# Two chunks to a statistic, and a diagonal of reciprocal deviations in place of the normalised copy

## The chip, the cores and the metric

The kernel is one launch on the eight cores of a Trainium2 chip. Its time is the device time of the slowest core, in microseconds. Three runs of the kernel before gave 1955.14, 1966.18 and 1970.78, so the median is 1966.18. The trace shown below is of a fourth execution, which took 1962.29, on its slowest core, number 1.

## The reference, cut to what matters

A sequence of 8192 rows of 512 features goes through two layers, each with a layer norm on its input, a layer norm on its output and a residual. The first is a state space layer whose input projection is what the change touches:

```python
def _layernorm(x, axis=-1, eps=1e-05):
    m = jnp.mean(x, axis=axis, keepdims=True)
    v = jnp.var(x, axis=axis, keepdims=True)
    return (x - m) / jnp.sqrt(v + eps)
...
x_in = x @ in_W.T + in_b
u = jnp.swapaxes(x_in, 1, 2)
...
dtA = A * dt[:, None].astype(jnp.complex64)
K = jnp.exp(dtA[:, :, None] * jnp.arange(Lseq, dtype=jnp.float32))
Ceff = Cc * (jnp.exp(dtA) - 1.0) / A
k = 2.0 * jnp.einsum('hn,hnl->hl', Ceff, K).real
```

Here `x` of the projection is already `_layernorm(x)`. The kernel `k` is convolved with `u` over the whole sequence; then come a gated linear unit, an output projection, and a second layer whose weights are mixed from eight experts. None of that is touched.

## The kernel before, in words

Each of the eight cores projects the whole sequence for itself. The function `project_and_powers` (line 74) cuts the 8192 rows into 64 chunks of 128 and runs the five engines beside each other, ordered by semaphores. Two works are woven together in it.

**The projection**, chunk by chunk. A step `s` of each engine does one part for several chunks at different stages. Engines run their own instructions in program order, so the order within a step matters:

- SyncE loads chunk c into a ring of four `x_t` buffers.
- ScalarE, in one step: the sum of chunk s+4 (`total`, L576, an identity whose accumulator is read out), the high half `xn_hi` of the transposed chunk s+1 (L584), the copy of the finished `u` of chunk s-1 out of PSUM (L590), the squares of chunk s+3 with the mean as bias (L598), and the normalised rows `xn` of chunk s+2 (L607).
- VectorE, in one step: `shift` of chunk s+2, which is minus the mean times the reciprocal deviation (L320), the low half `xn_lo` of chunk s+1 (L326), `minus_mean` of chunk s+4 (L335) and `var` of chunk s+3 (L341). The statistics are columns of 128x1.
- GpSimd raises `var` to the power -1/2 (L672), giving `rstd`.
- TensorE, in one step: four transposes of `xn` of chunk s+1 into `tp` (L286), then for chunk s the bias (L296) and twelve matmuls of 128x512 (the function `three_pass`, L69: high by high, low by high and high by low) into `up`, a ring of two.

`u` lies in SBUF as 128 rows of 512 features by 64 chunks, so the elements of one chunk lie 64 apart.

**The state space setup and the powers.** VectorE's first work is a chain of small instructions that makes the exponentials and weights of the state space layer, in buffers that alias `pw`, as does the staged W (`w_stage`). After each share of that chain it calls `chunk()`, which does one step of the projection. When the chain ends, VectorE begins fourteen rounds of powers. A round has two halves, and each half comes behind one step of the projection. The first half begins with a copy into a `pw` buffer (L179) that waits for the save of two rounds before; the last multiplication of a round is shared with ScalarE, which scales eight blocks (`scale_top`, L210), and VectorE adds them (L219, L220). SyncE then saves the round with eight transfers (L263), in its queue between the loads of x. Which load a save stands behind is set by `late`, which counts from the steps that the setup has taken. GpSimd has four rounds of its own. The function ends at a barrier, and the convolution begins behind it with loads of the powers.

The step loop of ScalarE and the barrier are plain:

```python
for s in range(-4, max(CH + 1, done[0] + 2 * ROUNDS + 1)):
    step(s)
    b, half = round_at(s)
    if half == 0 and 1 <= b <= ROUNDS:
        scale_top(act, b - 1)
```

## Time and profile before

| what | value |
|---|---|
| median of three runs | 1966.18 us (1955.14 to 1970.78) |
| the profiled execution | 1962.29 us |
| its span on core 1 | 1960.5 us, and 1.8 us around it |
| busy, of the span: TensorE, VectorE, ScalarE, GpSimd | 83%, 63%, 46%, 27% |
| the first transposes, the rounds of powers, the first load of the convolution | from 27.7, 163.34 and 365.25 us |

All times below are from the start of the span. PE is TensorE, DVE is VectorE, ACT is ScalarE, POOL is GpSimd, SPq is SyncE's queue of transfers. A row of the timeline gives the start, the duration, the engine and line, the output and the inputs by their names in the program, the shape, and in brackets the idle time of that engine before it and what ended it. Statistics all lie in one tensor and are shown as `columns`; the squares and sums are shown by the scratch output `passed_on`. Neighbouring instructions of one kind are drawn together, with their count behind an x; durations of instructions that overlap on one engine add up to more than the time that passes.

### The profile page before, as it was taken

The page shows a single profiled execution, that of the slowest core. Times are in us where ns is not written, and L with a number is a line of the kernel's source. Part 1 is how long each engine was busy: PE and PEld are TensorE (multiplying, and loading weights), DVE is VectorE, ACT ScalarE, POOL GpSimd, SP SyncE. Part 2 cuts the span into 40 slices and gives each one's busy share as a digit, 9 for nine tenths or more (in the row PEclk, how much of TensorE's full clock was granted, in tenths as well). Part 3 has the DMA queues.
Part 4 walks back from the last instruction along what each step waited for, and adds up shares of the span by engine and source line. Part 5 has one row for each costly group of instructions (what it writes and reads, how often), then busy time and mean ns, then how long its engine had stood idle before and what let it go on. Part 6 is the DMA issues. An engine that isn't in the chain of part 4 may idle for free. (4 is left out here: it accounts for less than half of the span.)

```text
span 1960.5 us, 28826 instructions; the slowest of 8 cores (1930.8 to 1960.5 us)
## 1 busy us (share of the span) xinstructions
PE 1625.9 (83%) x9603; PEld 1229.6 (63%) x9603; DVE 1244.3 (63%) x3251; ACT 896.6 (46%) x1988; POOL 528.2 (27%) x669
## 2 busy tenths in 40 slices
PE   3997667566889999947999999999999995287887
PEld 3775545344555555536777777777777773166665
DVE  4887778279162620046667666677677763899985
ACT  5997667355766655442333333333333321132212
POOL 1323445300000000004433333334444441122213
PEclk9999777787887655568999999999999997588988
DMA  3222655566888887789755555555555411799991
GB/s 84 73 71 75 133 115 118 141 149 138 203 206 201 215 195 179 165 205 192 182 130 129 129 129 129 129 129 129 129 129 124 116 46 43 235 304 303 323 323 62
DMA packets 261843, 304.61 MB, mean 155 GB/s; under 512 B 18808, under 2 KB 179832, under 8 KB 261696
## 3 DMA queue, kind: packets, MB, share of 16 engines
q1 hardware_dynamic: 223472, 282.13, 56.7%
q10 hardware_dynamic: 37072, 18.28, 3.2%
q0 software_dynamic: 1152, 2.36, 0.5%
q8 instruction: 77, 1.26, 0.3%
q14 instruction: 70, 0.57, 0.1%
HBM read 266.53 MB, written 103.28 MB: 189 GB/s over the span
## 5 line engine op out<-in xcount | busy, mean ns | idle before, releaser
L1395 POOL TENSOR_TENSOR rstdc<-varc,minus_half 128x1 f32<-128x1 f32 x192 | 153.3, 799 | 885.5 <-DVE varc L1259 885.5
L69 PE MATMUL zp<-g_hi,gw_hi 128*128 128x512 f32 x512 | 208.3, 407 | 28.4 <-DVE gw_lo L1358 24.4
L69 PE MATMUL zp<-g_hi,gw_lo 128*128 128x512 f32 x512 | 204.1, 399 | 0.0
L69 PE MATMUL zp<-g_lo,gw_hi 128*128 128x512 f32 x512 | 204.1, 399 | 0.0
L833 PE MATMUL yp<-pg_out,carry 128*128 128x128 f32 x512 | 174.8, 436 | 29.2 <-ACT carry L910 29.2
L1739 DVE SCALAR_TENSOR_TENSOR mixed<-expert,gate,mixed 128x1024 f32<-128x1024 f32 x112 | 167.1, 1492 | 8.5 <-DMA expert<-tw_d 1.7
L833 PEld LDWEIGHTS yp<-pg_out,carry 128*128 128x128 f32 x512 | 109.8, 266 | 98.2 <-issue 67.3
L910 ACT ACTIVATE carry<-states 32x126 f32<-32x126 f32 x512 | 157.7, 308 | 24.2 <-DVE states L975 17.0
L1204 ACT ACTIVATE hp<-hp,gate_bias 128x512 f32<-128x512 f32 x64 | 42.4, 662 | 253.9 <-PE hp L69 253.9
L968 DVE TENSOR_TENSOR scan_a<-scan_same,states 128x64 f32<-128x64 f32 x248 | 55.7, 225 | 159.0 <-ACT states L867 150.6
L828 PE MATMUL yp<-taps,u 128*64 128x128 f32 x1024 | 152.9, 390 | 0.0
L1180 ACT ACTIVATE work<-zp,half_bias 128x512 f32<-128x512 f32 x64 | 43.9, 686 | 198.4 <-PE zp L69 198.4
L69 PEld LDWEIGHTS zp<-g_hi,gw_hi 128*128 128x128 f32 x512 | 97.8, 191 | 50.3 <-DVE gw_lo L1358 24.7
L286 PE MATMUL tp<-ident,xn 128*128 128x128 f32 x256 | 46.9, 312 | 89.4 <-ACT xn L607 89.0
L1325 DVE SCALAR_TENSOR_TENSOR work<-work 128x512 f32<-128x512 f32 x64 | 44.2, 691 | 111.4 <-ACT work L1182 111.4
L69 PEld LDWEIGHTS zp<-g_hi,gw_lo 128*128 128x128 f32 x512 | 97.5, 190 | 23.3
L69 PEld LDWEIGHTS zp<-g_lo,gw_hi 128*128 128x128 f32 x512 | 97.9, 191 | 21.4
L69 PE MATMUL up<-w_hi,xn_hi 128*128 128x512 f32 x256 | 109.6, 428 | 0.0
L69 PE MATMUL up<-w_lo,xn_hi 128*128 128x512 f32 x256 | 108.5, 424 | 0.0
L69 PE MATMUL up<-w_hi,xn_lo 128*128 128x512 f32 x256 | 107.6, 420 | 0.0
L69 PE MATMUL hp<-x_hi,gt_hi 128*128 128x512 f32 x256 | 101.9, 398 | 4.5 <-ACT hp L1204 3.1
L672 POOL TENSOR_TENSOR columns<-columns,minus_half 128x1 f32<-128x1 f32 x64 | 54.4, 850 | 188.5 <-DVE columns L341 188.1
(260 smaller groups left out, 4047.5 us busy)
## 6 DMA issues: line engine op xcount, KB each, us to landing
expert<-tw_d SPq DMA_DIRECT2D x128, 512.0 KB, 6.0
taps<-kernel_d SPq DMA_DIRECT2D x128, 256.0 KB, 5.5
tw_d<-in_TW1T SPq DMA_DIRECT2D x64, 512.0 KB, 11.3
tw_d<-in_TW2T SPq DMA_DIRECT2D x64, 512.0 KB, 12.9
x_t<-in_x_rev SPq DMA_DIRECT2D x64, 256.0 KB, 2.9
pg_in<-powers_d SPq DMA_DIRECT2D x128, 128.0 KB, 5.1
pg_out<-powers_d SPq DMA_DIRECT2D x128, 128.0 KB, 4.3
y_d<-y_s ACTq DMA_DIRECT2D x64, 256.0 KB, 5.0
```

The costliest lines, as they stand in the source:

```text
L69: done = nc.tensor.matmul(out_, a, b, start=(first and k == 0 and m == 0), stop=(last and k == pairs - 1 and m == 2))
L286: last = nc.tensor.transpose(tp[:, c % 2, k * P:(k + 1) * P], xn[:, c % 2, k * P:(k + 1) * P], ident[:, :])
L672: nc.gpsimd.tensor_tensor(rstd[:, i], var[:, i], minus_half[:, :], ALU.pow).then_inc(rstd_ready, 1)
L828: nc.tensor.matmul(yp[CH * h:CH * h + CH, n % YR, j, pair], u[:, g * Q + q, :], taps[:, r, q], start=True, stop=False, skip_group_check=True)
L833: last = nc.tensor.matmul(yp[:, n % YR, j, pair], carry[:, n % CR, pair].rearrange("p h c j -> p j (h c)")[:, j], pg_out[:, r, pair], star ...
L910: last = nc.scalar.activation(carry[to:to + N, n % CR, q // 2, q % 2, 1:CH], states[N * q:N * q + N, b % XR, 1:CH, m, g:g + PAIR], ACT.Copy)
L968: nc.vector.tensor_tensor(scan_a[:, :, :], same, S[:, c], ALU.mult).then_inc(scan_op, 1)
L1180: nc.scalar.activation(th[:, m % 2], zp[:, m % 2, 1], ACT.Tanh, bias=half_bias[:, o:o + 1], scale=0.5).then_inc(th_ready, 1)
L1204: nc.scalar.activation(hp[:, :], hp[:, :], ACT.Relu, bias=gate_bias[:, o:o + 1], scale=1.0, accum_out=gate_sum[:, o, b:b + 1]).then_inc(h_ ...
L1325: nc.vector.scalar_tensor_tensor(za[:, m % 2], th[:, m % 2], 1.0, za[:, m % 2], ALU.add, ALU.mult).then_inc(v_ready, 1)
L1395: nc.gpsimd.tensor_tensor(rstdc[:, which, i], varc[:, which, i], s.minus_half[:, :], ALU.pow).then_inc(root[which], 1)
L1739: nc.vector.scalar_tensor_tensor(mixed[:, p % 2], expert[:, a % RING], gate[:, e:e + 1], base_w[:, :] if e == 0 else mixed[:, p % 2], ALU. ...
```

## The change

The layer norm is taken apart in another way. The mean is taken out of W: TensorE multiplies the staged W by a matrix of 1/512 (`averager`), which gives the mean over the input features in every row, and VectorE subtracts it. The reciprocal deviation is put on a diagonal: ScalarE scales the identity by `rstd` into `spread` (128x128), and instead of transposing normalised rows TensorE multiplies the raw rows `x_t` by `spread` in float32, which transposes and scales at once. `xn` and `shift` are gone. The mean, the variance and the power are taken for two chunks in one instruction, at every second step. `u` is copied for two chunks at a time from a ring of three in PSUM; where the pair wraps round the ring, in two instructions. The sum of a chunk is taken one step earlier, and `x_t` has six buffers, freed by the turning matmuls.

```diff
-        x_t = sb("x_t", [P, 4, D])
-        xn = sb("xn", [P, 2, D])
+        XT = 6
+        x_t = sb("x_t", [P, XT, D])
+        spread = sb("spread", [P, 2, P])
...
-        columns = sb("columns", [P, 6, 4, 1])
-        total, minus_mean, squares, var, rstd, shift = (columns[:, i] for i in range(6))
+        columns = sb("columns", [P, 5, 4, 1])
+        total, minus_mean, squares, var, rstd = (columns[:, i] for i in range(5))
+        averager = spread[:, 1]
...
-        up = ps("up", [P, 2, 512])
+        UR = 3
+        up = ps("up", [P, UR, 512])
...
+        first_p = up[:, (CH - 3) % UR, 0:G // QUADS]
...
-        first_p = ps("first_p", [P, G // QUADS])
...
-                pe.wait_ge(ident_step, 2)
+                pe.wait_ge(averager_set, 1)
+                pe.wait_ge(w_loaded, 16)
+                for k in range(KD):
+                    last = nc.tensor.matmul(up[:, 1, :], averager, w_stage[:, k], start=(k == 0), stop=(k == KD - 1))
+                last.then_inc(w_mean_ready, 1)
                 pe.wait_ge(w_split, 2)
 
                 def step(s):
                     c = s + 1
                     if 0 <= c < CH:
 
-                        pe.wait_ge(xn_ready, c + 1)
+                        pe.wait_ge(spread_ready, c + 1)
                         if c >= 2:
                             pe.wait_ge(lo_ready, c - 1)
                         for k in range(KD):
-                            last = nc.tensor.transpose(tp[:, c % 2, k * P:(k + 1) * P],
-                                                       xn[:, c % 2, k * P:(k + 1) * P], ident[:, :])
+                            last = nc.tensor.matmul(tp[:, c % 2, k * P:(k + 1) * P],
+                                                    x_t[:, c % XT, k * P:(k + 1) * P], spread[:, c % 2],
+                                                    start=True, stop=True)
                         last.then_inc(tp_ready, 1)
                     if 0 <= s < CH:
 
                         pe.wait_ge(lo_ready, s + 1)
-                        if s >= 2:
-                            pe.wait_ge(u_stored, s - 1)
+                        if s >= UR:
+                            pe.wait_ge(u_stored, (s - UR) // 2 + 1)
                         if s == 0:
                             pe.wait_ge(bias_split, 3)
-                        nc.tensor.matmul(up[:, s % 2, :], ones_rows[:, :], bias_rows[:, :], start=True, stop=False)
-                        three_pass(nc, up[:, s % 2, :], KD,
+                        nc.tensor.matmul(up[:, s % UR, :], ones_rows[:, :], bias_rows[:, :], start=True, stop=False)
+                        three_pass(nc, up[:, s % UR, :], KD,
...
+                pe.wait_ge(u_stored, CH // 2 - 1)
...
-                    c = s + 2
-                    if 0 <= c < CH:
-
-                        dve.wait_ge(rstd_ready, c + 1)
-                        i = c % 4
-                        nc.vector.tensor_tensor(shift[:, i], minus_mean[:, i], rstd[:, i],
-                                                ALU.mult).then_inc(shift_ready, 1)
...
-                    c = s + 4
-                    if 0 <= c < CH:
+                    c = s + 5
+                    if 0 <= c < CH and c % 2:
 
                         dve.wait_ge(total_ready, c + 1)
-                        i = c % 4
-                        nc.vector.tensor_scalar(minus_mean[:, i], total[:, i], -1.0 / D, None,
+                        both = slice(c % 4 - 1, c % 4 + 1)
+                        nc.vector.tensor_scalar(minus_mean[:, both], total[:, both], -1.0 / D, None,
                                                 ALU.mult).then_inc(mean_ready, 1)
                     c = s + 3
-                    if 0 <= c < CH:
+                    if 0 <= c < CH and c % 2:
                         dve.wait_ge(squares_ready, c + 1)
-                        i = c % 4
-                        nc.vector.tensor_scalar(var[:, i], squares[:, i], 1.0 / D, EPS, ALU.mult,
+                        both = slice(c % 4 - 1, c % 4 + 1)
+                        nc.vector.tensor_scalar(var[:, both], squares[:, both], 1.0 / D, EPS, ALU.mult,
                                                 ALU.add).then_inc(var_ready, 1)
 
-                done[0] = -4
+                done[0] = -5
+                dve.wait_ge(w_mean_ready, 1)
+                nc.vector.tensor_tensor(w_stage, w_stage, up[:, 1, :].unsqueeze(1).to_broadcast([P, KD, D]),
+                                        ALU.subtract).then_inc(w_centred, 1)
...
-                act.wait_ge(w_loaded, 16)
+                act.wait_ge(w_centred, 1)
...
-                    c = s + 4
+                    c = s + 5
                     if 0 <= c < CH:
 
                         i = c % 4
-                        act.wait_ge(x_loaded[i], 16 * (c // 4) + 16)
+                        act.wait_ge(x_loaded[c % XT], 16 * (c // XT) + 16)
                         if c >= 1:
                             act.wait_ge(total_ready, c)
-                        if c >= 2:
-                            act.wait_ge(squares_ready, c - 1)
+                        if c >= 3:
+                            act.wait_ge(squares_ready, c - 2)
                         hold(act, act_passed)
-                        nc.scalar.activation(passed_on[:, :], x_t[:, i], ACT.Identity, bias=0.0,
+                        nc.scalar.activation(passed_on[:, :], x_t[:, c % XT], ACT.Identity, bias=0.0,
...
-                    if 0 <= c < CH:
+                    if 0 <= c < CH and c % 2:
 
                         act.wait_ge(u_ready, c + 1)
-                        nc.scalar.activation(u[:, :, c], up[:, c % 2, :], ACT.Copy).then_inc(u_stored, 1)
+                        first, second = (c - 1) % UR, c % UR
+                        if second > first:
+                            nc.scalar.activation(u[:, :, c - 1:c + 1], up[:, first:second + 1].rearrange("p c d -> p d c"),
+                                                 ACT.Copy).then_inc(u_stored, 1)
+                        else:
+                            nc.scalar.activation(u[:, :, c - 1], up[:, first], ACT.Copy)
+                            nc.scalar.activation(u[:, :, c], up[:, second], ACT.Copy).then_inc(u_stored, 1)
                     c = s + 3
                     if 0 <= c < CH:
 
-                        act.wait_ge(mean_ready, c + 1)
-                        act.wait_ge(total_ready, min(c + 2, CH))
+                        act.wait_ge(mean_ready, c // 2 + 1)
+                        act.wait_ge(total_ready, min(c + 3, CH))
                         hold(act, act_passed)
                         i = c % 4
-                        nc.scalar.activation(passed_on[:, :], x_t[:, i], ACT.Square, bias=minus_mean[:, i],
+                        nc.scalar.activation(passed_on[:, :], x_t[:, c % XT], ACT.Square, bias=minus_mean[:, i],
                                              scale=1.0, accum_out=squares[:, i]).then_inc(squares_ready, 1)
                     c = s + 2
                     if 0 <= c < CH:
 
-                        act.wait_ge(shift_ready, c + 1)
+                        act.wait_ge(rstd_ready, c // 2 + 1)
+                        if c == 0:
+                            act.wait_ge(ident_step, 2)
                         if c >= 2:
                             act.wait_ge(tp_ready, c - 1)
                         i = c % 4
-                        nc.scalar.activation(xn[:, c % 2], x_t[:, i], ACT.Identity, bias=shift[:, i],
-                                             scale=rstd[:, i]).then_inc(xn_ready, 1)
-
-                for s in range(-4, max(CH + 1, done[0] + 2 * ROUNDS + 1)):
+                        nc.scalar.activation(spread[:, c % 2], ident[:, :], ACT.Identity, bias=0.0,
+                                             scale=rstd[:, i]).then_inc(spread_ready, 1)
+
+                for s in range(-5, max(CH + 1, done[0] + 2 * ROUNDS + 1)):
...
-                    if s >= 4:
-                        sp.wait_ge(xn_ready, s - 3)
-                    sp.dma_start(x_t[:, s % 4, :], x_rev[ds(s, 1)].rearrange("a p d -> (a p) d")
-                                 ).then_inc(x_loaded[s % 4], 16)
+                    if s >= XT:
+                        sp.wait_ge(tp_ready, s - XT + 1)
+                    sp.dma_start(x_t[:, s % XT, :], x_rev[ds(s, 1)].rearrange("a p d -> (a p) d")
+                                 ).then_inc(x_loaded[s % XT], 16)
 
                 def save_round(b):
                     sp.wait_ge(pw_top, 2 * (b + 1))
                     save(sp, ds(b * GB, GB), pw[:, b % 2], pw_saved[b % 2])
 
 
-                late = done[0] + 8
+                late = done[0] + 10
...
+                nc.gpsimd.memset(averager, 1.0 / D).then_inc(averager_set, 1)
...
-                    if 0 <= c < CH:
-
-                        pool.wait_ge(var_ready, c + 1)
-                        i = c % 4
-                        nc.gpsimd.tensor_tensor(rstd[:, i], var[:, i], minus_half[:, :],
+                    if 0 <= c < CH and c % 2:
+
+                        pool.wait_ge(var_ready, c // 2 + 1)
+                        both = slice(c % 4 - 1, c % 4 + 1)
+                        nc.gpsimd.tensor_tensor(rstd[:, both, 0], var[:, both, 0], minus_half[:, :].to_broadcast([P, 2]),
```

The order of ScalarE, before: two steps in the steady part of the setup. `passed_on,columns<-x_t` is the sum, `passed_on,columns<-x_t,columns` the squares.

```order
L576 ACTIVATE passed_on,columns<-x_t 128x512 [waits squares_ready,x_loaded2,total_ready]
L584 ACTIVATE xn_hi<-tp 128x512 [waits u_ready,tp_ready]
L590 ACTIVATE u<-up 128x512 [waits u_ready]
L598 ACTIVATE passed_on,columns<-x_t,columns 128x512 [waits mean_ready,total_ready]
L607 ACTIVATE xn<-x_t,columns 128x512 [waits tp_ready,shift_ready]
L576 ACTIVATE passed_on,columns<-x_t 128x512 [waits squares_ready,x_loaded3,total_ready]
L584 ACTIVATE xn_hi<-tp 128x512 [waits u_ready,tp_ready]
L590 ACTIVATE u<-up 128x512 [waits u_ready]
L598 ACTIVATE passed_on,columns<-x_t,columns 128x512 [waits mean_ready,total_ready]
L607 ACTIVATE xn<-x_t,columns 128x512 [waits tp_ready,shift_ready]
```

And of the change, an even step and an odd one:

```order
L581 ACTIVATE passed_on,columns<-x_t 128x512 [waits squares_ready,x_loaded5,total_ready]
L589 ACTIVATE xn_hi<-tp 128x512 [waits u_ready,tp_ready]
L597 ACTIVATE u<-up 128x512x2 [waits u_ready]
L609 ACTIVATE passed_on,columns<-x_t,columns 128x512 [waits mean_ready,total_ready]
L620 ACTIVATE spread<-ident,columns 128x128 [waits tp_ready,rstd_ready]
L581 ACTIVATE passed_on,columns<-x_t 128x512 [waits squares_ready,x_loaded0,total_ready]
L589 ACTIVATE xn_hi<-tp 128x512 [waits u_ready,tp_ready]
L609 ACTIVATE passed_on,columns<-x_t,columns 128x512 [waits mean_ready,total_ready]
L620 ACTIVATE spread<-ident,columns 128x128 [waits tp_ready,rstd_ready]
```

The wait for `shift_ready`, a product of VectorE, has become one for `rstd_ready`, GpSimd's result, and one copy of u serves two steps.

The order of VectorE, before, in one step and the setup chain behind it (`pw_tmp` and `pw` hold the chain's values):

```order
L320 TENSOR_TENSOR columns<-columns 128x1 [waits rstd_ready,setup_step]
L326 TENSOR_TENSOR xn_lo<-tp,xn_hi 128x512 [waits hi_ready]
L335 TENSOR_SCALAR columns<-columns 128x1 [waits total_ready]
L341 TENSOR_SCALAR columns<-columns 128x1 [waits squares_ready]
L417 TENSOR_SCALAR pw_tmp<-pw_tmp 128x128
L418 TENSOR_TENSOR pw<-pw_tmp 128x128 [waits setup_step]
```

And of the change, from an even step over the chain to the odd one:

```order
L328 TENSOR_TENSOR xn_lo<-tp,xn_hi 128x512 [waits hi_ready,setup_step]
L337 TENSOR_SCALAR columns<-columns 128x2 [waits total_ready]
L343 TENSOR_SCALAR columns<-columns 128x2 [waits squares_ready]
L421 TENSOR_SCALAR pw_tmp<-pw_tmp 128x128
L422 TENSOR_SCALAR pw_tmp<-pw_tmp 128x128 [waits setup_step]
L423 TENSOR_TENSOR pw<-pw_tmp 128x128 [waits setup_step]
L420 TENSOR_SCALAR pw_tmp<-pw 128x128 [waits setup_step]
L421 TENSOR_SCALAR pw_tmp<-pw_tmp 128x128 [waits setup_step]
L422 TENSOR_SCALAR pw_tmp<-pw_tmp 128x128 [waits setup_step]
L423 TENSOR_TENSOR pw<-pw_tmp 128x128 [waits setup_step]
L328 TENSOR_TENSOR xn_lo<-tp,xn_hi 128x512 [waits hi_ready,setup_step]
```

The shift is gone, and the mean and the variance stand in every second step, two columns wide.

## Rows read from the trace of the kernel before

**Rows 1.** VectorE's waits, 163 to 365 us: what waits, for what; total us, times, longest.

```profile
DVE pw L179 <- DMA powers_d<-pw: 31.5, 12, 3.7
DVE columns L320 <- POOL columns L672: 2.4, 1, 2.4
```

**Rows 2.** Timeline of SyncE and VectorE, one round: start, us, instruction, [idle before <-releaser].

```profile
253.43 4.20 SPq L263 DMA_DIRECT2D powers_d<-pw  x8
...
260.53 0.73 DVE L179 COPY pw<-kept 128x8 f32<-128x8 f32 x2 [2.29 <-DMA powers_d<-pw]
...
266.70 4.16 SPq L263 DMA_DIRECT2D powers_d<-pw  x8
```

**Rows 3.** Windows: length, busy us of PE, PEld, DVE, ACT, POOL, clock, DMA share, GB/s.

```profile
100.00:120.00 20.00, 20.00 (x95) 15.19 (x93) 17.19 (x34) 19.32 (x39) 6.95 (x6) 1.00 0.25 77
1674.00:1675.00 1.00, 1.00 (x2) 0.00 (x0) 1.00 (x2) 0.00 (x0) 0.00 (x0) 0.50 0.92 172
```

**Rows 4.** Timeline of all engines around 102 us, one chunk.

```profile
99.68 1.09 ACT L590 ACTIVATE u<-up 128x512 f32<-128x512 f32 x1
...
100.55 0.70 ACT L598 ACTIVATE passed_on<-x_t,columns 128x512 f32<-128x512 f32 x1
...
101.17 0.20 ACT L598 ACTIVATION_READ_ACCUMULATOR passed_on<-x_t,columns 128x1 f32 x1
...
101.40 0.15 DVE L341 TENSOR_SCALAR columns<-columns 128x1 f32<-128x1 f32 x1 [0.76 <-ACT passed_on L598]
...
101.63 1.46 POOL L672 TENSOR_TENSOR columns<-columns,minus_half 128x1 f32<-128x1 f32 x1 [2.71 <-DVE columns L341]
101.74 0.39 PE L69 MATMUL up<-w_hi,xn_lo 128*128 128x512 f32 x1
...
102.12 0.66 PE L286 MATMUL tp<-ident,xn 128*128 128x128 f32 x4
...
102.53 0.48 PE L296 MATMUL up<-bias_rows,ones_rows 128*128 128x512 f32 x1
...
102.81 0.60 ACT L584 ACTIVATE xn_hi<-tp 128x512 fp32r<-128x512 f32 x1
...
103.31 1.08 ACT L590 ACTIVATE u<-up 128x512 f32<-128x512 f32 x1
```

**Rows 5.** Timeline of VectorE and TensorE from the start to the rounds.

```profile
14.26 0.29 DVE L368 TENSOR_SCALAR pw_tmp<-pw_tmp 128x256 f32<-128x256 f32 x1 [14.26 <-DMA skip<-in_D_skip]
...
20.82 2.29 DVE L389 TENSOR_TENSOR w_lo<-pw,w_hi 128x2048 fp32r<-128x2048 f32 x1
...
30.84 1.12 PE L286 MATMUL tp<-ident,xn 128*128 128x128 f32 x4 [2.09 <-ACT xn L607]
...
36.31 0.60 PE L286 MATMUL tp<-ident,xn 128*128 128x128 f32 x4
...
163.26 0.15 DVE L341 TENSOR_SCALAR columns<-columns 128x1 f32<-128x1 f32 x1 [0.84 <-ACT passed_on L598]
```

**Rows 6.** Timeline of TensorE, float32 products of later stages.

```profile
621.73 0.50 PE L833 MATMUL yp<-pg_out,carry 128*128 128x128 f32 x2
622.17 0.44 PE L828 MATMUL yp<-taps,u 128*64 128x128 f32 x4
...
1673.45 2.04 PE L1537 MATMUL banks<-tb,gate_T 8*128 8x512 f32 x2 [4.60 <-DMA tb<-in_Tb]
```

**Rows 7.** Instruction groups of ScalarE: shapes, count, busy us, mean ns, idle before.

```profile
L210 ACT ACTIVATE top_tmp<-pw,w_pow 128x128 f32<-128x128 f32 x112 | 33.7, 357 | 6.7 <-DVE pw L193 6.7
```

**Rows 8.** GpSimd's power, 20 to 180 us: shortest, median, longest ns, first and last start.

```profile
L672 POOL TENSOR_TENSOR columns<-columns,minus_half x41: 547/613/1818, 25.2 to 175.3; 128x1 f32<-128x1 f32 x41
```

**Rows 9.** DMA issues, first 20 us: count, KB each, us to landing.

```profile
pw<-in_in_WT SPq DMA_DIRECT2D x1, 1024.0 KB, 8.7
```

**Rows 10.** Timeline of TensorE, the transposes behind two gaps.

```profile
175.36 1.11 PE L286 MATMUL tp<-ident,xn 128*128 128x128 f32 x4 [2.92 <-ACT xn L607]
...
182.23 0.66 PE L286 MATMUL tp<-ident,xn 128*128 128x128 f32 x4 [1.78 <-ACT xn L607]
```

12 lines of the change are left out of this document (6 added, 6 removed).

## The prediction

> **What bounds the kernel now.** I read the waits first, from the end backwards. VectorE's waits from 163 to 365 us [rows 1] show what paces the fourteen rounds of powers: twelve times it waits for a save of powers to land, 31.5 us together. The timeline of one round [rows 2] shows the cycle: SyncE issues eight saves at 253.43, VectorE can refill that buffer at 260.53 after 2.29 us of waiting, and the next eight saves go out at 266.70, so this round lasts 13.27 us. Whatever happens to the projection inside a round is hidden as long as two chunks need less than that. The convolution begins when the last save has landed, so what moves the start of the rounds moves the end of the kernel.
>
> The stage before the rounds is another matter. Twenty microseconds of it, from 100 to 120 [rows 3], have ScalarE busy for 19.32 and TensorE for 20.00, VectorE for 17.19. Seen closely [rows 4], one chunk is a loop through ScalarE and TensorE: transposes at 102.12, high half at 102.81, copy of u at 103.31, then the square, and the normalisation behind it releases the next transposes. From VectorE's `var` at 101.40 [rows 4] to the last one before the rounds at 163.26 [rows 5] there are 17 steps, 61.86 us or **3.64 us a chunk**. The right thing to notice is what is *not* in that loop: the reciprocal deviation. In [rows 4] `var` ends at 101.55, GpSimd's power runs from 101.63 to 103.09, and VectorE uses it only in its next step. Its 1.46 us cost nothing.
>
> **The change part by part.** One chunk's work on TensorE is **3.50 us** at full clock: its last matmul starts at 101.74 and gives way after some 0.23 (0.39 is shown, but they overlap), at 101.97; its transposes came 3.64 before those of 102.12 [rows 4], at 98.48.
>
> *The diagonal in place of the transposes.* Four transposes take 0.41 (102.12 to the bias matmul at 102.53) [rows 4]. The nearest row to four 128x128 float32 products is L833: two of them in 0.44 (621.73 to 622.17) [rows 6], so four take 0.88, **0.47 more**. The other bound is L1537 [rows 6]: two 512-column float32 products in 2.04 at a granted clock of 0.50 [rows 3], so 0.13 for 128 columns at full clock, four 0.51, 0.10 more. I take L833: same shape, same type, same clock. The Trainium skill, "FP8 and Floating Point Precision", TensorE Precision Notes, says that true FP32 takes four passes through the array; by it a product of 128 columns is an estimated 0.21 us at 2.4 GHz, which agrees with L833's 0.22 and not with 0.13, and the sum by it is the one below.
>
> *ScalarE's own work.* The normalisation of 512 columns goes and a 128-column `spread` comes: the nearest row is L210, 0.357 [rows 7]. The copy of u comes every second step, for two chunks. A single one now holds the queue for 0.87 (99.68 to 100.55) where the high half, of as many elements, holds it for 0.50 (102.81 to 103.31) [rows 4]; u is written in single elements far apart, and now in pairs. So a pair lies between 1.0 (twice 0.50) and 1.74 (twice 0.87). Every third pair wraps round the ring of three and is copied as two, 1.74 for sure. I take 1.0 for the others, because the writes are half as many for the elements: 1.25 on average. By work alone ScalarE would then need less than TensorE.
>
> *The wait that appears.* `spread` of an even chunk c stands right behind the square of chunk c+1 in ScalarE's order, and needs the deviation of the *pair* (c, c+1), so of the square just issued. What had a step of slack is now on the loop, once in two chunks. In an even step, from the start of its turning matmuls: 0.69 to the high half [rows 4] and 0.47 for the dearer products; 0.50 to the copy; 1.25 for the copy; 0.82 for the square with its accumulator (100.55 to 101.17 and 0.20); 0.03 and 0.15 for `var`; 0.08 to GpSimd, all [rows 4]; the power; 0.36 for `spread`; and 0.05 each, as the hops just named, from GpSimd and to TensorE. The power takes 0.547 at its shortest [rows 8] and 1.46 where it runs beside a long VectorE instruction, as in [rows 4]; VectorE goes on with such work after `var` here too, so I take the middle, 1.0, and 0.05 for a second column: 1.05. The sum is **5.50 us**. TensorE has 3.97 of work in it (3.50 + 0.47), so it idles about 1.5.
>
> In an odd step the pair's deviation is long there: ScalarE's 0.69 + 0.47 + 0.50 + 0.82 + 0.36 is below TensorE's **3.97**, which decides. A pair of chunks takes 9.47 against 7.28 now.
>
> *The start.* VectorE's first setup instruction runs at 14.26 [rows 5]. Now W minus its mean comes before it: W lands 8.7 us after its issue in the first microsecond [rows 9], at some 9.4; then four 512-column float32 products at a cold clock, 1.0 each by L1537 or 1.76 by L833 at half clock, then 2.29 on VectorE (L389 at 20.82, the same shape [rows 5]). That ends at 15.8 to 18.8, 1.5 to 4.5 later than 14.26; no row has this form at this clock, so I take the middle, 3. ScalarE's split of W, which now waits for it, follows in time for the subtraction at 20.82, itself moved by the 3. The turning of chunk 1, at 30.84 now [rows 5], comes at about 34.2 (0.4 for the first power, of two columns behind two squares).
>
> *The sum.* The changed kernel's setup ends with the `var` of step 34, an even one. From 34.2: a first pair of 6.0 + 4.0 (TensorE is still slow, as in the 5.47 from 30.84 to 36.31 [rows 5], and 0.5 more), sixteen pairs of 9.47, and 3.9 from the last turning to the end of `var`: 199.6. Against 163.4 now (163.26 + 0.15 [rows 5]) that is **+36.2**. The 2.4 us that VectorE waits for GpSimd in the rounds [rows 1] go with the shift: -2.4. Then TensorE's clock: after a gap of 2.92 the four transposes took 1.11, the clock at its lower level, 1.2 GHz; after one of 1.78 they took 0.66, the upper [rows 10]. My gap is 1.5, but some 2.5 where a pair copied singly meets a power of 1.46. I count two in seventeen, each 1.8 (5.47 against 3.64): +3.7. In the rounds two chunks take 9.47 and the eight scaled copies 2.9 (8 x 0.357 [rows 7]), of which the odd step hides about half: some 11 to 12, below 13.27, so nothing more. The ring of six, the larger ring in PSUM and the columns in pairs are free: loads already arrive ahead, and the columns lie beside ScalarE's work. In all +37.5. The profiled execution took 1962.29, so **2000 us**. The median of the three runs lies 3.9 above that execution, but they spread over 15.6, so I add nothing.
>
> **The rivals.**
> 1. *The clock falls in most pairs* (chance 0.12). For it: the gap of 1.5 lies not far below 1.78, and a power of 1.46 is common. Against: the gap of 1.78 did no harm. If half to all of seventeen pairs pay 1.8 instead of two: 2012 to 2027.
> 2. *The turning products are cheap* (0.12). By L1537's price each step is 0.37 shorter, a pair 8.73, and seventeen of them 12.6 less: 1987; with a power at its shortest in most pairs and no cold gap, 1978. Against it stands that L833 has the same form, L1537 another.
> 3. *The rounds come to be set by the chunks* (0.08). Two chunks with the scaled copies need 11 to 12 of 13.27; VectorE's `var` now waits for a square behind a copy, with the powers of the round queued behind it. The cover is the 2.29 at 260.53 [rows 2]. At 1 us beyond it over thirteen rounds: 2013.
> 4. *Not slower: the wait nearly disappears under TensorE* (0.10). If the power always ran quickly (0.65), products cost L1537's price and all pairs were copied in 1.0, the even step would be 4.5, the odd one 3.6, seventeen pairs 23 shorter, and with no cold gap the kernel would end at 1973; the start at its lower bound, 1.5 less, and the four column operations that fall away from each of VectorE's rounds (about 0.15 each, as `var` in [rows 4], thirteen times, if they lie on the round's path, 7.8) bring 1964, no worse than now. For it speaks the shortest power [rows 8]; against it that VectorE resumes its long instructions right after `var`. It decides from the point at which copy and power together stay below 1.7. Faster by over 1% needs TensorE's bare pace in both steps as well.
>
> That the change does not do what it says holds for a third of the pairs, which is in the sum.
>
> **How the numbers follow.** Forecast 0.58, rivals 0.12, 0.12, 0.08 and 0.10. The forecast's own range is 1986 to 2013: the start +-1.5, the copies up to 8 more (every pair at 1.74) and the products and powers about -10 to +5. A measurement of this kernel can tell about 1%, 19.7 us, from no change, so slower begins at 1986 against the median of 1966.18. Slower by over 1%: the forecast and rivals 1 and 3, less a little at the forecast's lower edge, 0.77. Within 1%: rival 2 and most of 4, 0.19. Faster by over 1%: 0.04. The range 1974 to 2022 leaves out rival 4 and the upper part of rival 1.
>
> **What would show it.** In the changed profile the power on GpSimd should come every 9.5 us before the rounds, and ScalarE's `spread` should be listed as waiting for GpSimd's columns once a pair, 1.3 us or more each. The four turning products should stand 0.22 apart. The pair copy should show 1.0 to 1.3. VectorE's first copy of the rounds should come near 200. If `spread` waits for nothing, the wait step is wrong; if the rounds are longer than 13.3, the cover was.

## The result, and the profile after

The changed kernel takes 2002.51 us (median of four runs, 1997.30 to 2003.06) against 1961.58 for the kernel before in the same comparison: the ratio is 1.0214 with a 95% interval of 1.0170 to 1.0258, so it is slower by 1.7 to 2.6%. The forecast was 2000, in a range of 1974 to 2022. Runs in which the cores of one die show a lowered clock are left out of all ratios here, and of the one such execution that was profiled (experiment 3) only the cores of the other die are read; where a median is given, it is of all runs.

The slowest core of the profiled execution is core 7, with a span of 2001.3 us. First the loop before the rounds, an odd step and an even one, in the timeline of all engines (columns as in [rows 4]):

```profile
101.11 1.16 PE L293 MATMUL tp<-spread,x_t 128*128 128x128 f32 x8 [1.19 <-ACT spread L620]
...
105.10 1.05 PE L293 MATMUL tp<-spread,x_t 128*128 128x128 f32 x8
...
105.91 0.48 PE L304 MATMUL up<-bias_rows,ones_rows 128*128 128x512 f32 x1
...
106.19 0.60 ACT L589 ACTIVATE xn_hi<-tp 128x512 fp32r<-128x512 f32 x1 [1.67 <-PE tp L293]
...
106.68 1.10 ACT L597 ACTIVATE u<-up 128x1024 f32<-128x1024 f32 x1
...
107.65 0.70 ACT L609 ACTIVATE passed_on<-x_t,columns 128x512 f32<-128x512 f32 x1
...
108.50 0.17 DVE L343 TENSOR_SCALAR columns<-columns 128x2 f32<-128x2 f32 x1 [0.85 <-ACT passed_on L609]
...
108.75 1.60 POOL L686 TENSOR_TENSOR columns<-columns,minus_half 128x2 f32<-128x2 f32 x1 [8.13 <-DVE columns L343]
110.38 0.40 ACT L620 ACTIVATE spread<-ident,columns 128x128 f32<-128x128 f32 x1 [1.91 <-POOL columns L686]
...
110.83 1.16 PE L293 MATMUL tp<-spread,x_t 128*128 128x128 f32 x8 [1.72 <-ACT spread L620]
```

This answers to [rows 4]. The even step runs from 105.10 to 110.83, 5.73 us. The variance ends at 108.67, and only then can GpSimd begin; its power takes 1.60, and ScalarE has stood idle for 1.91 us when `spread` starts at 110.38. TensorE has waited 1.72 by 110.83. The odd step before it, 101.11 to 105.10, takes 3.99 and shows no such wait. The waits of ScalarE over the whole stage, and TensorE's busy time from 45 to 165 us (columns as in [rows 3]):

```profile
ACT spread L620 <- POOL columns L686: 24.3, 17, 2.1
```

```profile
45.00:165.00 120.00, 99.83 (x502) 82.55 (x501) 66.96 (x120) 68.77 (x159) 15.45 (x12) 0.96 0.18 52
```

Seventeen waits of 1.4 us on average, one to a pair: 24.3 us. TensorE is busy for 99.83 of 120, where in the same stretch of the kernel before it was busy for 119.31.

The start and the end of the stage, TensorE and VectorE, answering to [rows 5] and [rows 9]:

```profile
9.38 6.58 PE L281 MATMUL up<-pw,spread 128*128 128x512 f32 x8 [9.38 <-DMA pw<-in_in_WT]
...
15.99 2.29 DVE L348 TENSOR_TENSOR pw<-pw,up 128x2048 f32<-128x2048 f32 x1 [15.99 <-PE up L281]
...
36.06 2.08 PE L293 MATMUL tp<-spread,x_t 128*128 128x128 f32 x8 [1.68 <-ACT spread L620]
...
41.48 1.05 PE L293 MATMUL tp<-spread,x_t 128*128 128x128 f32 x8
...
206.58 0.24 DVE L182 COPY pw<-kept 128x8 f32<-128x8 f32 x2
```

The four products for the mean of W take 6.58 us, VectorE's subtraction begins at 15.99, the turning of chunk 1 comes at 36.06 (30.84 before), and the first round of powers at 206.58 (163.34 before). Between the turning of chunk 2 at 41.48 and that of chunk 36 at 208.00 lie 17 pairs, **9.80 us each**. In three of them (three or four on each core) TensorE's clock fell:

```profile
69.88 1.16 PE L293 MATMUL tp<-spread,x_t 128*128 128x128 f32 x8 [1.93 <-ACT spread L620]
...
90.36 2.08 PE L293 MATMUL tp<-spread,x_t 128*128 128x128 f32 x8 [2.78 <-ACT spread L620]
...
95.91 1.05 PE L293 MATMUL tp<-spread,x_t 128*128 128x128 f32 x8
```

Behind a gap of 1.93 us the eight instructions took 1.16, behind one of 2.78 they took 2.08 (the granted clock from 90.4 to 93.0 is 0.50, the lower level), and the step that began so lasted 5.55 instead of 3.99. The other two are at 120.85 and 151.87, behind 2.03 and 2.53.

In the rounds, VectorE's longest wait (columns as in [rows 1]):

```profile
DVE pw L182 <- DMA powers_d<-pw: 29.1, 12, 3.0
```

The waits for saves remain, 29.1 us in 12, and no wait for the high half is left there. On this core the first load of the convolution comes at 405.16, 198.6 after the first round; before, on the core of the rows, it came at 365.25, 201.9 after. So +43.2 at the first round became +39.9 at the convolution and +40.8 in the span. These are two different cores; over all eight the first round moved by 43.7 us on average, and the stretch from there to the convolution is 195.2 on average (191.1 to 199.0) against 196.7 before (192.8 to 202.1).

### The profile page after: what moved, and what is told of

It is laid out like the page before. It is cut to its first block and busy times, and to the rows that moved or that the text cites. A ratio compares the mean times of both kernels' runs of the same rounds, so it can differ in the third digit from the quotient of the medians.

```text
span 2001.3 us, 29175 instructions; the slowest of 8 cores (1963.3 to 2001.3 us)
## 1 busy us (share of the span) xinstructions
PE 1663.1 (83%) x9867; PEld 1265.5 (63%) x9867; DVE 1235.4 (62%) x3124; ACT 855.4 (43%) x1967; POOL 498.0 (25%) x638
## 5 line engine op out<-in xcount | busy, mean ns | idle before, releaser
L69 PE MATMUL zp<-g_hi,gw_hi 128*128 128x512 f32 x512 | 208.5, 407 | 27.0 <-DVE gw_lo L1372 23.1
L69 PE MATMUL zp<-g_lo,gw_hi 128*128 128x512 f32 x512 | 204.5, 399 | 0.0
L1194 ACT ACTIVATE work<-zp,half_bias 128x512 f32<-128x512 f32 x64 | 44.0, 688 | 199.0 <-PE zp L69 199.0
L293 PE MATMUL tp<-spread,x_t 128*128 128x128 f32 x512 | 76.0, 295 | 55.8 <-ACT spread L620 55.8
L293 PEld LDWEIGHTS tp<-spread,x_t 128*128 128x128 f32 x512 | 68.8, 203 | 74.2 <-ACT spread L620 54.3
```

Source lines behind the costliest of these rows:

```text
L69: done = nc.tensor.matmul(out_, a, b, start=(first and k == 0 and m == 0), stop=(last and k == pairs - 1 and m == 2))
L293: last = nc.tensor.matmul(tp[:, c % 2, k * P:(k + 1) * P], x_t[:, c % XT, k * P:(k + 1) * P], spread[:, c % 2], start=True, stop=True)
L1194: nc.scalar.activation(th[:, m % 2], zp[:, m % 2, 1], ACT.Tanh, bias=half_bias[:, o:o + 1], scale=0.5).then_inc(th_ready, 1)
```

## The experiments

"Rounds" below is the time of VectorE's first copy of the rounds of powers, read from the profile; over the eight cores it is 161.7 to 163.7 us before and 204.5 to 208.5 after.

**1. The square first.** ScalarE's order alone, and VectorE's to match it:

```diff
 ScalarE, in step(s), behind the sum of chunk s+5:
+  squares of chunk s+3
   xn_hi of chunk s+1
   u of chunks s-2 and s-1 (even steps)
-  squares of chunk s+3
   spread of chunk s+2
 VectorE, in step(s):
+  var of chunks s+2 and s+3 (even steps)
   xn_lo of chunk s+1
   minus_mean of chunks s+4 and s+5 (even steps)
-  var of chunks s+2 and s+3 (even steps)
```

> The changed kernel with one thing moved: ScalarE squares chunk s+3 ahead of the high half of chunk s+1, and VectorE takes the variance ahead of the low half. The same instructions, so the power of a pair can run beside the high half and the copy of u. Theory (the statistics of a pair lie on the loop of the even step): an even step falls from 5.7 us to between 4.0 and 4.3, a pair from 9.8 to 8.0 to 8.3 with no cold spells of TensorE; the rounds of powers start at about 179 to 182 us instead of 206.6, and the kernel takes 1973 to 1980 us. Rival A (the dearer products and the work of the engines set the pace, the wait is only where the slack shows): the pair stays above 9 us and the kernel at 1992 to 2003. Rival B (the copy of two chunks is what lengthens the even step): ScalarE's high half, copy and diagonal still follow each other, the pair stays near 9 us, 1990.

Measured: 1961.55 us, ratio to the kernel before 1.0010 (0.9989 to 1.0030). The whole loss is gone, with the float32 products, the diagonal, the pairs and the later start all in place; the kernel came out 11 us below the lower end of what I expected. The timeline of core 0, all engines:

```profile
106.48 1.05 PE L293 MATMUL tp<-spread,x_t 128*128 128x128 f32 x8
...
107.57 0.60 ACT L600 ACTIVATE xn_hi<-tp 128x512 fp32r<-128x512 f32 x1 [1.28 <-PE tp L293]
...
107.92 0.69 POOL L688 TENSOR_TENSOR columns<-columns,minus_half 128x2 f32<-128x2 f32 x1 [7.28 <-DVE columns L328]
108.07 1.08 ACT L608 ACTIVATE u<-up 128x1024 f32<-128x1024 f32 x1
...
110.34 1.05 PE L293 MATMUL tp<-spread,x_t 128*128 128x128 f32 x8
...
114.19 1.05 PE L293 MATMUL tp<-spread,x_t 128*128 128x128 f32 x8
```

The power now runs from 107.92 to 108.61, beside the high half and the copy of u, and nobody waits. It is also shorter: 0.69 us each time from 45 to 165 us, where it took 0.69 to 1.81 in the changed kernel, so the move took the wait away both by its place and by a shorter power. An even step takes 3.86 us (106.48 to 110.34), and so does the odd one behind it. Rounds begin at 169.1 to 170.9 on six cores, earlier than I expected (179): I had put the even step at 4.0 to 4.3, and TensorE's own step is 3.86 where its matmuls follow each other without a gap. On these six cores the rounds still begin some 7 us later than before, and the kernel's time is level because the stretch from the first round to the convolution is shorter, 189 to 196 us against 193 to 202; why it is, no run here isolates. Two cores came at 188 and 189; they are the subject of the last section.

**2. Single statistics.** The pairs undone for mean, variance and power, everything else as in the changed kernel:

```diff
-if 0 <= c < CH and c % 2:
+if 0 <= c < CH:
-    both = slice(c % 4 - 1, c % 4 + 1)
-    nc.gpsimd.tensor_tensor(rstd[:, both, 0], var[:, both, 0], minus_half[:, :].to_broadcast([P, 2]), ALU.pow)
+    nc.gpsimd.tensor_tensor(rstd[:, i], var[:, i], minus_half[:, :], ALU.pow)
...
```

> The changed kernel with one part undone: mean, variance and power for each chunk by itself, as in the kernel before; the diagonal, the centred W, the copies of u in pairs and both rings stay. Theory: the deviation has a step of slack again, nothing waits for GpSimd, every step is TensorE's 3.97 us; a pair takes 7.95 to 8.1, the rounds start at 176 to 180 us, the kernel takes 1970 to 1977 us. What then stays above the kernel before (12 to 15 us) is the price of the float32 products and the later start. Rival A (products and copies cause the loss): 1992 to 2003. Rival B (the pair copy lengthens even steps): pair 8.6 or more, 1983 or more.

Measured: 1967.0 us, ratio 1.0043 (1.0018 to 1.0068); rounds at 173.0 to 176.2. TensorE on core 0:

```profile
103.23 1.16 PE L293 MATMUL tp<-spread,x_t 128*128 128x128 f32 x8 [0.53 <-ACT spread L620]
...
107.21 1.05 PE L293 MATMUL tp<-spread,x_t 128*128 128x128 f32 x8
...
111.06 1.05 PE L293 MATMUL tp<-spread,x_t 128*128 128x128 f32 x8
```

One step of 3.98 with a gap of 0.53 in front (behind a pair that was copied singly), then 3.85 each. So the pairing of the statistics, with the order it met, made some 35 of the 41 us, 32 of them before the rounds; the rest is again a shorter stretch to the convolution (190 to 194 us). Experiments 1 and 2 take the wait away in different ways and agree. They also set a bound on the rest: with float32 products in place and no wait, the kernel is between 0.1 and 0.4% above the one before.

**3. The power twice.** The reverse: the wait is made longer.

```diff
+nc.gpsimd.tensor_tensor(spare[:, both, 0], var[:, both, 0], minus_half[:, :].to_broadcast([P, 2]), ALU.pow)
 nc.gpsimd.tensor_tensor(rstd[:, both, 0], var[:, both, 0], minus_half[:, :].to_broadcast([P, 2]), ALU.pow)
```

> The changed kernel with GpSimd computing the power of a pair twice, first into a spare column, so that the wait is longer by one power (0.7 to 1.0 us) once in a pair. Theory (the wait is on the loop): 17 pairs before the rounds get 0.7 to 1.0 longer, 12 to 17 us, and TensorE's gap of 0.8 to 2.8 becomes 1.5 to 3.8, so that its clock falls in more pairs than the three of now: 5 to 10 of them at 1.6 us each, 3 to 11 more. The kernel takes 2018 to 2031 us. Rival A (the wait only fills slack): 2000 to 2006.

Measured: 2019.14 us, ratio 1.0309 (1.0276 to 1.0342), 17 us above the changed kernel and at the low end of what the theory said. Rounds at 225.0 to 230.4 on cores 0 to 3. GpSimd and TensorE on core 1, and its window of 45 to 165 us:

```profile
111.61 1.06 POOL L686 TENSOR_TENSOR columns<-columns,minus_half 128x2 f32<-128x2 f32 x1 [10.71 <-DVE columns L343]
112.64 1.29 POOL L688 TENSOR_TENSOR columns<-columns,minus_half 128x2 f32<-128x2 f32 x1
...
125.37 1.16 PE L293 MATMUL tp<-spread,x_t 128*128 128x128 f32 x8 [2.97 <-ACT spread L620]
...
129.36 1.05 PE L293 MATMUL tp<-spread,x_t 128*128 128x128 f32 x8
...
136.66 1.19 PE L293 MATMUL tp<-spread,x_t 128*128 128x128 f32 x8 [3.29 <-ACT spread L620]
...
137.58 0.70 PE L304 MATMUL up<-bias_rows,ones_rows 128*128 128x512 f32 x1
...
142.23 1.05 PE L293 MATMUL tp<-spread,x_t 128*128 128x128 f32 x8
```

```profile
45.00:165.00 120.00, 93.27 (x441) 76.75 (x440) 58.97 (x99) 59.19 (x139) 23.11 (x20) 0.90 0.17 47
```

The wait is on the loop: with the second power an even step is longer by 0.5 to 1.3 us than on the same core of the changed kernel, some 15 in 17 pairs. The clock fell more often too, as I expected: seven odd steps before the rounds took 5.4 to 6.8 us on this core instead of 3.98, and five to seven on each of cores 0 to 3, where the changed kernel has three or four; the granted clock from 45 to 165 us is 0.90, against 0.96 on the core shown there. Together they cost some 13 us here and some 5 there. Such a step need not begin slowly. Behind the gap of 3.29 the turning products still took 1.19, but the bias matmul behind them took 0.70 instead of 0.47, the granted clock from 138 to 140 us is 0.50, and the step ended after 5.57 (136.66 to 142.23). The length of the gap does not decide by itself: the gap of 2.97 was followed by a step of 3.99 (125.37 to 129.36), one of 2.30 at 201.56 by a step of 5.57.

**4. TensorE kept busy.** Five matmuls fill the gap of even steps, into a slot that the next chunk overwrites:

```diff
+if 4 <= s < 34 and s % 2 == 0:
+    pe.wait_ge(u_stored, s // 2)
+    for _ in range(5):
+        nc.tensor.matmul(up[:, (s + 1) % UR, :], ones_rows[:, :], bias_rows[:, :], start=True, stop=True)
```

> The changed kernel with TensorE kept busy in even steps before the rounds: five more matmuls of 512 columns (some 1.15 us) behind the chunk's own, into the next slot of the ring, where the next chunk overwrites them. Theory: the three cold spells (a step of 5.55 instead of 3.97 behind gaps of 2.78, 2.03 and 2.53) are the clock's answer to the gap; with the gap filled to 0.5 or so on average and 1.7 at most, none is left, the stage ends 4 to 5 us earlier, 1996 to 1999 us. Where the gap was only 0.8 the filler itself delays the turning matmuls by 0.3, at most 2 us in all. Rival: the spells have another cause (the long powers themselves) and stay: 2001 to 2006.

Measured: 1992.92 us, ratio 1.0168 (1.0134 to 1.0203). TensorE on core 5, and the window of 45 to 165 us:

```profile
108.27 1.16 PE L293 MATMUL tp<-spread,x_t 128*128 128x128 f32 x8 [0.58 <-ACT spread L625]
...
112.25 1.05 PE L293 MATMUL tp<-spread,x_t 128*128 128x128 f32 x8
...
118.27 1.16 PE L293 MATMUL tp<-spread,x_t 128*128 128x128 f32 x8 [0.85 <-ACT spread L625]
```

```profile
45.00:165.00 120.00, 112.04 (x580) 92.68 (x578) 69.76 (x130) 71.77 (x165) 16.15 (x13) 1.00 0.20 56
```

The gaps shrink to 0.5 to 0.9 (1.6 at most), the granted clock is 1.00 where it was 0.96, and no slow step is left: rounds at 200.0 to 202.8, 5.6 earlier on average, for the expected 4 to 5. The median is 9.6 below that of the changed kernel, but the intervals of the two ratios overlap, so only the 5.6 in the stage is shown.

The runs so far give the price of a pair of chunks, from the turning of chunk 2 to that of chunk 36: 7.3 us before, 7.74 in experiment 1 (on its six cores), 9.53 here (with the five matmuls in it), 9.8 to 9.9 in the changed kernel. So of the 2.5 us by which a pair grew, the wait is about 1.8, what the products and the rest of the change cost without it is about 0.4, and the clock is about 0.3.

**5. The mean of one block.** One product instead of four for the mean of W, so that three quarters of the mean are left out:

```diff
-for k in range(KD):
-    last = nc.tensor.matmul(up[:, 1, :], averager, w_stage[:, k], start=(k == 0), stop=(k == KD - 1))
+last = nc.tensor.matmul(up[:, 1, :], averager, w_stage[:, 0], start=True, stop=True)
```

> The changed kernel with one instead of four products for the mean of W (so three quarters of the mean are left out). The four took 6.58 us at the cold clock, one takes 1.65. Theory (the later start goes through to the end): VectorE's subtraction ends 4.9 us earlier, the setup chain starts when its loads are there, at about 14.3 instead of 18.2, and all behind it comes 3.9 us earlier: rounds at 201 to 204 us, the kernel at 1996 to 2000. Rival (the first chunks wait for other things, loads of x and the bias, so the start is hidden): 2001 to 2004.

Measured: 1998.43 us, ratio 1.0198 (1.0155 to 1.0241). The one product on core 0:

```profile
7.48 2.04 PE L280 MATMUL up<-pw,spread 128*128 128x512 f32 x2 [7.48 <-DMA pw<-in_in_WT]
```

The setup chain began at 14.9 on average over the eight cores instead of 16.9 (on core 0 at 15.04 instead of 16.74, and there it waited 3.18 for its own loads), the turning of chunk 1 came 1.9 earlier, and the rounds began at 203.2 to 205.6, 2.6 earlier on average. The start goes through to the rounds in the size of what it gained, 1.9, not the 3.9 expected; slow steps were fewer as well, 25 over the eight cores against 28. In the kernel's time 4 us are within the spread.

**6. The copy in pairs, alone.** The kernel before, with the pair copy and the ring of three in PSUM and nothing else:

```diff
-nc.scalar.activation(u[:, :, c], up[:, c % 2, :], ACT.Copy).then_inc(u_stored, 1)
+if second > first:
+    nc.scalar.activation(u[:, :, c - 1:c + 1], up[:, first:second + 1].rearrange("p c d -> p d c"), ACT.Copy)...
+else:
+    ...
```

> The kernel before with one part of the change alone: u copied for two chunks at a time from a ring of three in PSUM. ScalarE's work falls from 3.64 us a chunk to about 3.4 (1.0 or 1.74 for a pair, 1.25 on average, instead of twice 0.87), and TensorE's 3.50 would be the bound. Theory (the loop of a step counts, not the sum of work): the lump stands between the high half and the square in every second step, and there the loop is 0.69 + 0.50 + 1.25 + 0.82 + 0.72 + 0.06 = 4.0 us, longer than TensorE's work, while the odd step is TensorE's 3.50; a pair takes 7.5 against 7.28, the rounds of powers start at 166 to 168 us instead of 163.4, and the kernel takes 1960 to 1966 us, 0 to 4 us more than before. Rival (ScalarE's work is the bound): a pair takes 7.0, the rounds start at 159, the kernel takes 4 to 5 us less, 1955.

Measured: 1957.14 us, ratio 1.0003 (0.9986 to 1.0021); rounds at 162.9 to 166.6, 1.8 later on average. Core 0, ScalarE and TensorE:

```profile
100.50 1.10 ACT L594 ACTIVATE u<-up 128x1024 f32<-128x1024 f32 x1
...
101.46 0.70 ACT L606 ACTIVATE passed_on<-x_t,columns 128x512 f32<-128x512 f32 x1
...
103.03 0.66 PE L287 MATMUL tp<-ident,xn 128*128 128x128 f32 x4
...
106.53 0.60 PE L287 MATMUL tp<-ident,xn 128*128 128x128 f32 x4
...
107.05 0.60 ACT L578 ACTIVATE passed_on<-x_t 128x512 f32<-128x512 f32 x1 [1.15 <-DMA x_t<-in_x_rev]
...
110.69 0.66 PE L287 MATMUL tp<-ident,xn 128*128 128x128 f32 x4 [0.57 <-ACT xn L615]
```

The pair copy holds the queue for 0.96 us, little more than a single one did. ScalarE's work fell (17.7 of 20 us instead of 19.3), and nothing came of it. The odd step is TensorE's 3.50 (103.03 to 106.53). The even one is longer, because the copy stands in its loop: on this core mostly 3.66 where the pair is copied in one instruction, and 4.50 at every third pair, which wraps round the ring and is copied in two. The even step in the rows, 4.16 (106.53 to 110.69), is an exception: in it ScalarE's sum waited 1.15 for a load. From chunk 2 to chunk 36 a pair takes 7.48 on average against 7.31 on the same core before, near the 7.5 expected; the rounds came earlier than the expected 166 to 168. The theory of the loop holds also where the wait for paired statistics is absent.

**7 and 8. The square first in the kernel before, and a fifth buffer.** Experiment 6 with ScalarE's squares moved as in experiment 1; then with a ring of five x buffers in addition:

```diff
-x_t = sb("x_t", [P, 4, D])
+x_t = sb("x_t", [P, 5, D])
```

> The same, and ScalarE squares chunk s+3 ahead of the high half of chunk s+1 as in the first experiment; transposes, xn, shift and single statistics as before. Theory: the square leaves the loop, an even step is 0.69 + 0.50 + 1.25 + 0.72 + 0.06 = 3.2 and TensorE's 3.44 to 3.50 sets every step: a pair 6.9 to 7.0, the rounds start at 157 to 160 us, the kernel takes 1953 to 1957 us, 4 to 7 less than before: a version ahead of both. Rival (something else paces the setup, VectorE's chain or the loads): 163 and 1960.

> The kernel before with u copied in pairs, the square ahead of the high half, and a ring of five x buffers instead of four (a sixth has no room beside xn). With four, ScalarE's sum waited for a load of x 1.15 to 1.46 us in some steps of the two runs with pairs, and TensorE stood idle for 0.2 to 0.9 us behind it. Theory: with a buffer more the loads are early, every step is TensorE's 3.45 to 3.50, the rounds start at 156 to 158 us (159 with four); in the rounds ScalarE no longer waits for loads that stand behind the saves, and their stretch up to the convolution falls from 196 us to 190 to 193, as in the first experiment with its ring of six. The kernel takes 1945 to 1952 us, 0.3 to 0.6% less than before. Rival (the rounds are set by the saves alone, the ring changes nothing there): 1952 to 1956, no measurable difference.

Measured with four buffers: 1954.45 us, ratio 0.9998 (0.9976 to 1.0021); rounds at 158.1 to 161.2, 4 earlier. Core 0, ScalarE and TensorE:

```profile
102.74 0.60 PE L287 MATMUL tp<-ident,xn 128*128 128x128 f32 x4
...
103.37 0.60 ACT L578 ACTIVATE passed_on<-x_t 128x512 f32<-128x512 f32 x1 [1.46 <-DMA x_t<-in_x_rev]
...
107.21 0.66 PE L287 MATMUL tp<-ident,xn 128*128 128x128 f32 x4 [0.87 <-ACT xn L615]
```

The kernel's time did not follow: no difference from the kernel before is shown, where I expected 4 to 7 us less. One step of 4.47 remains on this core, where ScalarE's sum waited 1.46 for a load of x. With five buffers: 1958.62 us where the kernel before had 1962.74, ratio **0.9968 (0.9944 to 0.9992)**; rounds at 156.9 to 159.7. That puts it slightly ahead of the kernel before, by about 0.3%, in the size of what was won in the stage (4.9 us on average); the interval ends close to 1, and the time is above the 1945 to 1952 expected. The rounds themselves did not get shorter (192 to 200 us), against what I expected, and ScalarE's waits for loads in them did not go: 14.1 us on core 0 from 165 to 355 us, 14.3 before.

**9. The fifth buffer alone,** in the kernel before:

> The kernel before with a ring of five x buffers and nothing else. Theory: ScalarE's work of 3.64 us a chunk sets the pace before the rounds, so they start at 163 as before; in the rounds ScalarE's waits for loads of x (10 waits, 21 us on the core shown) go, and if they lengthen the rounds, the stretch from the first round to the convolution falls from 193 to 202 us to 189 to 193 and the kernel takes 4 to 8 us less. Rival (ScalarE is not on the rounds' path): nothing changes, 1957.

Measured: 1959.0 us, ratio 1.0004 (0.9978 to 1.0030), rounds at 162.7 to 166.5, and 192 to 200 us from there to the convolution (193 to 202 before). ScalarE's waits for loads in the rounds fell from 14.3 to 5.6 us on core 0 and from 21.4 to 6.8 on core 1 (165 to 355 us), and the rounds stayed as long. The rival holds: these waits were not on their path.

## Why the prediction was right, point by point

**The wait that appears** was the main step, and it held in its place and size. Predicted were 5.50 us for an even step with a power of 1.05 and a copy of 1.25; the even step shown took 5.73 with 1.60 and 0.97, and over the stage the even steps averaged 5.54 and the power 1.11. The sum came closer than its terms: the power ranges from 0.69 to 1.81. Experiments 1 and 2 show that the wait is the cause, since the loss goes with it, and experiment 3 that the loop follows its length. The odd step was put at 3.97 and took 3.99. A pair came at 9.80 against 9.47 and, with 3.7 us of cold steps spread over them, 9.69.

**The turning products: right in size, and read wrongly.** They take 0.81 (105.10 to 105.91) behind other matmuls and 0.92 (101.11 to 102.03) behind a gap, 0.4 to 0.5 more than the transposes, as the forecast had it. But the rows that it rested on do not say what it read in them [rows 6]. The groups of TensorE after, and two of before (line, shapes, count, busy us, mean ns, idle):

```profile
L293 PE MATMUL tp<-spread,x_t 128*128 128x128 f32 x512 | 76.0, 295 | 55.8 <-ACT spread L620 55.8
...
L281 PE MATMUL up<-pw,spread 128*128 128x512 f32 x8 | 6.6, 998 | 9.4 <-DMA pw<-in_in_WT 9.4
```

```profile
L833 PE MATMUL yp<-pg_out,carry 128*128 128x128 f32 x512 | 174.8, 436 | 29.2 <-ACT carry L910 29.2
...
L1537 PE MATMUL banks<-tb,gate_T 8*128 8x512 f32 x2 | 2.0, 1122 | 4.6 <-DMA tb<-in_Tb 4.6
```

The 64 chunks have 256 turning products and 512 matmul instructions; the mean of W has four products and eight. So a float32 product shows as two instructions. The two of L1537 are then *one* product of 512 columns in 2.04 us at half clock, 0.25 for 128 at full clock and no cheaper than the turning products. Experiment 5 shows the same directly: one product of 512 columns, two instructions, 2.04 us. The two of L833 in 0.44 are one product too, twice as slow as the turning ones; why is open. The bounds of the forecast, 0.10 and 0.47 more, were both misread, and that the taken one fits is luck. Rival 2, which rested on L1537's price, had no ground. The four passes that the Trainium skill names ("FP8 and Floating Point Precision", TensorE Precision Notes) gave an estimated 0.21 for 128 columns, and the turning products of this trace agree: 0.20 to 0.23. L833, which the prediction set beside that estimate as 0.22, takes 0.44 a product and does not.

**The start** was mis-sized. The turning of chunk 1 was forecast at 34.2 and came at 36.06. I had taken the middle between two prices for the mean of W; the four products took 6.58, by the reading above 1.65 each, at the upper end. The cores differ here: the four products took 5.23 to 6.68, and over the eight cores the turning of chunk 1 moved from 30.3 to 34.7 on average, 4.5 us where 3.4 was forecast. Experiment 5 shows that this part goes through to the rounds.

**The clock**: two cold steps (steps in which the granted clock falls) of 1.8 were forecast, three of 1.6 came on this core and three or four on each, and experiment 4 shows their worth, 5.6 us in the stage. The step behind it, that the gap's length tells which pairs it hits, failed. In the changed kernel a gap of 1.83 was followed by a slow step on five cores and by a quick one on three, the longer gap of 1.93 by a quick one on all eight. That more and longer gaps bring more slow steps held (experiments 3 and 4), but rival 1 (it falls in most pairs) did not come at these gaps.

**The rounds** were forecast 2.4 us shorter and came 3.3 shorter on the cores compared, but 1.5 over all eight, where cores of one kernel differ by 8 to 9; so the size is not shown. Their cover held: from 207 to 405 us VectorE waited 0.7 us for a square and still 29.1 for saves, so rival 3 did not come. Rival 4 (the wait nearly disappears) did not come either.

The sum: +36.2 to the first round plus 3.7 for the clock was forecast, +43.2 came. Of the missing 3.3, the start is 1.9 and the third cold step about 1.0; the rest is spread over the pairs. The rounds gave 0.9 of it back, and the span ended 40.8 us later where 37.5 was forecast.

## What to carry to other kernels

Batching small instructions over two items saves work and costs slack: a pair's result is there only when its second member is, while the first member's user may stand right behind it. Before pairing a statistic, write down the loop of the step in which the pair closes, hop by hop, and compare it with the bound engine's work; if the loop is longer, move the producer ahead of what does not depend on it, as the square here. And a lower busy share of the engine that seemed to be the bound buys nothing while its longest step is longer than the next engine's work, as the pair copy alone showed.

## What the runs showed of the hardware that was not expected

- A product of float32 by float32 shows as two matmul instructions (512 for 256), a transpose as one (256 for 256). A product of 128 columns takes 0.20 to 0.23 us at full clock, one of 512 columns alone 2.04 (experiment 5, and L1537 at a granted clock of 0.50).
- Copying 1024 elements out of PSUM to pairs of neighbouring 4-byte places takes ScalarE 1.10 us, copying 512 to single places far apart 1.08 to 1.09 [rows 4].
- A gap of TensorE of 2.78 us was followed by a slow step on all eight cores of the changed kernel and by a quick one on seven of eight in experiment 5, where a gap of 1.93 was followed by a slow step on four. So the length of the gap does not decide alone; what else does, the runs don't show.
- In experiment 1 TensorE had no gap from 45 to 165 us. Six cores had a granted clock of 1.00. Cores 2 and 3 had one of 0.81, which is neither of the two levels, in every single microsecond from 45 to 175 us, and 1.00 from 176 on. Windows of core 0 and core 3, columns as in [rows 3]:

```profile
45.00:165.00 120.00, 120.00 (x653) 102.94 (x652) 86.51 (x187) 90.88 (x207) 11.05 (x16) 1.00 0.24 69
```

```profile
45.00:165.00 120.00, 120.00 (x565) 104.51 (x564) 74.95 (x148) 78.23 (x176) 9.64 (x14) 0.81 0.21 60
```

Both are busy for 120.00 of 120 us; core 3 did 565 matmul instructions where core 0 did 653, a step took 4.48 instead of 3.85, and its rounds began at 189 instead of 171. Why two cores and not the others is open. This execution took 1975.75, 14 more than the median of its kernel.
